# Attention heads scored two steps ahead of their weighted sums, in a post-norm transformer layer

**Profiler page.** How to read it: one execution, slowest core, us unless ns; L and a number is a source line. 1 busy time by engine, 2 the same in 40 slices (tenths; PEclk the granted TensorE clock), 3 DMA queues, 4 the chain that set the end, 5 groups by cost and what they waited for, 6 DMA issues and landing times.

```text
span 1411.3 us, 22736 instructions
## 1 busy us (share of the span) xinstructions
PE 1261.6 (89%) x6134; PEld 990.2 (70%) x6134; DVE 1045.7 (74%) x2305; ACT 915.7 (65%) x1717; POOL 295.4 (21%) x444
## 2 busy tenths in 40 slices
PE   9999999998887888877898679889788789999998
PEld 7888888887665666655687456656566568888886
DVE  7888888887888888887466688888888566554324
ACT  6877877777778778786354587787787435332222
POOL 0000000002332333332200323323333210122212
PEclk9999999999999999998999899999999989999999
DMA  5666665556778778775521688787787543412002
GB/s 192 214 204 203 224 208 191 177 197 165 181 163 185 176 164 187 173 170 122 189 88 49 156 210 182 164 186 174 163 190 170 136 124 113 163 34 65 12 0 90
DMA packets 375239, 217.25 MB, mean 154 GB/s; under 512 B 279360, under 2 KB 326160, under 8 KB 375200
## 3 DMA queue, kind: packets, MB, share of 16 engines
q1 hardware_dynamic: 374592, 215.21, 58.6%
q0 software_dynamic: 320, 1.05, 0.2%
q10 hardware_dynamic: 288, 0.52, 0.1%
HBM read 111.86 MB, written 37.75 MB: 106 GB/s over the span
## 4 chain that ended last, share of the span: by engine, by line
PE 48%; issue 32%; POOL 13%; DVE 3%; POOLq 1%; ACT 1%; DMA 1%; SPq 1%; DVEq 0%; ACTq 0%
PE bank L1745 9%; PE bank L1746 9%; PE bank L1747 9%; PE bank L1802 7%; PE bank L1803 7%; PE bank L1804 7%; POOL qk_lo L665 6%; POOL w_lo L682 4%; POOL neg_max L677 3%; DMA xraw<-xT 1%; POOLq L676 1%; DMA w_stage<-wv 0%; DVE xc_lo L1274 0%; PE bank L1767 0%; SPq L434 0%
## 5 line engine op out<-in xcount | busy, mean ns | idle before, releaser
L1500 DVE SCALAR_TENSOR_TENSOR pieces<-slots,inv_sum,pieces 128x512 f16<-128x512 f32 x256 | 229.0, 914 | 74.6 <-ACT pieces L972 69.6
L963 ACT ACTIVATE slots<-slots,neg_max,rq 128x512 f32<-128x512 f32 x256 | 205.5, 803 | 102.7 <-POOL neg_max L677 102.7
L972 ACT ACTIVATE pieces<-slots,inv_sum 128x512 f16<-128x512 f32 x256 | 176.2, 712 | 49.1 <-DVE inv_sum L1494 49.1
L665 POOL TENSOR_TENSOR qk_lo<-kbuf,qk_hi 128x512 fp32r<-128x512 f32 x64 | 95.9, 1499 | 509.3 <-ACT qk_hi L833 505.4
L1483 DVE CUSTOM_DVE_ANT_0 slots<-bank,rk_rows 128x512 f32<-128x512 f32 x256 | 162.6, 680 | 0.0
L1917 PE MATMUL bank<-w_hi,xT_hi 128*128 128x256 f32 x512 | 130.7, 287 | 17.9 <-DVE w_hi L1168 16.8
L1918 PE MATMUL bank<-w_hi,xT_lo 128*128 128x256 f32 x512 | 130.4, 286 | 0.0
L1802 PE MATMUL bank<-xc_hi,ws_hi 128*128 128x512 f32 x310 | 121.7, 393 | 0.8 <-ACT c_out L805 0.8
L1803 PE MATMUL bank<-xc_lo,ws_hi 128*128 128x512 f32 x310 | 120.6, 389 | 0.0
L1804 PE MATMUL bank<-xc_hi,ws_lo 128*128 128x512 f32 x310 | 120.6, 389 | 0.0
L682 POOL TENSOR_TENSOR w_lo<-w_stage,w_hi 128x512 fp32r<-128x512 f32 x64 | 85.7, 1358 | 139.7 <-DVE w_hi L1168 139.7
(11 more groups left out here) (229 smaller groups left out, 3197.5 us busy)
## 6 DMA issues: line engine op xcount, KB each, us to landing
kq_scratch<-c_out SPq DMA_DIRECT2D x128, 256.0 KB, 2.7
w_stage<-wv SPq DMA_DIRECT2D x48, 512.0 KB, 4.2
kbuf<-kq_scratch SPq DMA_DIRECT2D x64, 256.0 KB, 3.5
qbuf<-kq_scratch SPq DMA_DIRECT2D x64, 256.0 KB, 3.1
w_stage<-wo SPq DMA_DIRECT2D x32, 512.0 KB, 3.6
ws_stage<-wq SPq DMA_DIRECT2D x16, 512.0 KB, 4.4
ws_stage<-wk SPq DMA_DIRECT2D x15, 512.0 KB, 3.9
gu_stage<-gate_w SPq DMA_DIRECT2D x5, 512.0 KB, 4.2
```

The costliest lines, as they stand in the source:

```text
L665: nc.gpsimd.tensor_tensor(qk_lo[e][:, 1, :], kbuf[:, e, :], f(qk_hi[e][:, 1, :]), ALU.subtract)\
L963: nc.scalar.activation(slots[:, s, :], slots[:, s, :], ACT.Exp, bias=neg_max[:, s:s + 1], scale=rq[:, TC * of + c:TC * of + c + 1], accum_ ...
L972: nc.scalar.activation(pieces[e][:, c, 0:S], slots[:, s, :], ACT.Copy, scale=inv_sum[:, s:s + 1])\
L1500: nc.vector.scalar_tensor_tensor(pieces[e][:, c, S:2 * S], slots[:, s, :], inv_sum[:, s:s + 1], pieces[e][:, c, 0:S], ALU.mult, ALU.subtra ...
```

**Old kernel.**

- time, median of 3 runs: 1411.41 us (1411.39 to 1412.33)
- profiled execution, its own time: 1413.09 us
- profiled execution, span of the core: 1411.3 us
- PE busy: 1261.6 us (89%)
- DVE busy: 1045.7 us (74%)
- ACT busy: 915.7 us (65%)
- POOL busy: 295.4 us (21%)

**Reference program.**

```python
q = rms_norm(x @ Wq + bq, gq); k = rms_norm(x @ Wk + bk, gk); v = x @ Wv + bv   # INNER = 4096
attn = softmax(einsum('bhqd,bhkd->bhqk', q, k) / sqrt(128))
out = einsum('bhqk,bhkd->bhqd', attn, v)        # heads joined, then @ Wo + bo
x = layernorm(x + attention(x))
x = layernorm(x + ffn(x))                       # silu(gate) * up, then down, each with a LoRA of rank 16
```

**Modification.** Scores of head h+2, not h+1, are made in the step of head h; the weighted sum of head h follows them directly, and the values come last. ScalarE and VectorE make chunks 2 and 3 of the pieces of head h+1 at the beginning of step h, and chunks 0 and 1 of head h+2 in its second half. The loads of q and k run one head earlier. The transposes remain one for each chunk; their order on the queue is changed, half a head at a time between the loads. The first two heads and the last ones of each batch get steps of their own (cut here).

```diff
 (SyncE)
+                def step_loads(hh, e, p=None, more=True):
+                    transpose_p(h0 + hh + 1, 1 - e, 1)
+                    if p is not None:
+                        load_w(0, use0(b, "attend") + 2 + p, wv_v[:, :, bass.ds(p * W2 + 2 * W2, W2)])
+                    if more:
+                        next_qk(hh + 5, 1 - e)
+                    transpose_p(h0 + hh + 2, e, 0)
 
                 def pair_loads(p):
-                    load_w(0, use0(b, "attend") + 2 + p, wv_v[:, :, bass.ds(p * W2 + 2 * W2, W2)])
-                    sp.wait_ge(k_ready, h0 + 2 * p + 3)
-                    load_k(b, 2 * p + 4, 0)
-                    sp.wait_ge(q_ready, h0 + 2 * p + 3)
-                    load_q(b, 2 * p + 4, 0)
-                    for half in range(2):
-                        transpose_p(h0 + 2 * p + 1, 1, half)
...
+                    step_loads(2 * p, 0, p)
+                    step_loads(2 * p + 1, 1)
 (GpSimd)
-                with pool.Fori(0, PAIRS - 1) as p:
-                    for e in range(2):
-                        hh = 2 * p + e
-                        pool.wait_ge(s_done, TC * (h0 + hh + 1))
-                        k_low(h0 + hh + 2, e)
-                        for c in range(TC):
-                            neg_maxima(h0 + hh + 1, 1 - e, c)
-                    for part in range(2):
-                        wv_low(use0(b, "attend") + p + 2, part)
+                def step(hh, e, use=None, more=True):
+
+                    for c in range(TC):
+                        if use is not None and c < 2:
+                            wv_low(use, c)
+                        neg_maxima(h0 + hh + 2, e, c)
+                    if more:
+                        k_low(h0 + hh + 3, 1 - e)
 (ScalarE)
+                def next_qk(hh, e, pair):
+                    act.wait_ge(s_done, TC * (h0 + hh - 1))
+                    qk_high(hh, e, 0, pair)
+                    qk_high(hh, e, 1, pair)
...
+                def head_step(hh, e, pair, more=True, next_heads=True, early=None):
 
                     h = h0 + hh
                     if e == 0:
                         v_high(pair, 1)
...
+                    p_high(h + 1, 1 - e, 2)
+                    p_high(h + 1, 1 - e, 3)
+                    if more:
+                        exps(h + 2, e, 0)
...
+                    if more:
+                        exps(h + 2, e, 1)
+                    if next_heads:
+                        next_qk(hh + 3, 1 - e, pair + 1 + e)
+                    if more:
+                        exps(h + 2, e, 2)
+                        p_high(h + 2, e, 0)
+                        exps(h + 2, e, 3)
...
+                    if e and more:
                         act.wait_ge(pT_used, TC * h + 4)
                         v_high(pair + 1, 0)
-                    p_high(h + 1, 1 - e, 2)
-                    p_high(h + 1, 1 - e, 3)
+                    if more:
+                        p_high(h + 2, e, 1)
                     store_o(h, e, hh)
 (VectorE)
+                def head_step(hh, e, pair, use=None, more=True, next_q=True, between=()):
+
+                    h = h0 + hh
+                    if use is not None:
+                        next_wv(use, pair)
+                    if more:
+                        scale_scores(h + 2, e, 0)
                     if e == 0:
                         v_low(pair, 1)
...
+                    p_low(h + 1, 1 - e, 2)
+                    if more:
+                        scale_scores(h + 2, e, 1)
+                    p_low(h + 1, 1 - e, 3)
...
+                    if more:
+                        scale_scores(h + 2, e, 2)
+                        scale_scores(h + 2, e, 3)
+                    if next_q:
+                        q_low(h + 3, hh + 3, 1 - e)
+                    if more:
+                        invert_sums(h + 2, e, 0)
+                        p_low(h + 2, e, 0)
...
-                    invert_sums(h + 1, 1 - e, 1)
-                    if e:
+                    if e and more:
                         v_low(pair + 1, 0)
-                    p_low(h + 1, 1 - e, 2)
-                    p_low(h + 1, 1 - e, 3)
+                    if more:
+                        p_low(h + 2, e, 1)
+                        invert_sums(h + 2, e, 1)
 (TensorE)
-                def head_step(h, e, last, pair, fillers):
+                def head_step(h, e, more, pair, fillers):
...
-                    if not (last and e):
+                    if more:
                         for c in range(TC):
-                            scores(h + 1, 1 - e, c)
-                    for work in fillers:
-                        work()
+                            scores(h + 2, e, c)
                     for j in range(TC):
                         if e == 0 and j % 2 == 0:
                             pe.wait_ge(v_ready, 2 * pair + j // 2 + 1)
                         weighted(h, pair, e, j)
+                    for work in fillers:
+                        work()
```

More of the change, by code:

```diff
@@ L532, in _ @@
                     sp.wait_ge(xT_ready, KC)
-                    for half in range(2):
-                        transpose_p(h0, 0, half)
                 for e in range(2):
@@ L541, in _, with next_qk @@
                         load_w(0, use0(b, "attend") + 1, wv_v[:, :, W2:2 * W2])
-                if b == 0:
-                    for half in range(2):
-                        transpose_p(h0, 0, half)
-                def pair_loads(p):
-                    load_w(0, use0(b, "attend") + 2 + p, wv_v[:, :, bass.ds(p * W2 + 2 * W2, W2)])
-                    sp.wait_ge(k_ready, h0 + 2 * p + 3)
-                    load_k(b, 2 * p + 4, 0)
-                    sp.wait_ge(q_ready, h0 + 2 * p + 3)
-                    load_q(b, 2 * p + 4, 0)
-                    for half in range(2):
-                        transpose_p(h0 + 2 * p + 1, 1, half)
[L554 to L559, removed]
+                def next_qk(hh, e):
+                    sp.wait_ge(k_ready, h0 + hh - 1)
+                    load_k(b, hh, e)
+                    sp.wait_ge(q_ready, h0 + hh - 1)
+                    load_q(b, hh, e)
+                transpose_p(h0, 0, 0)
+                next_qk(4, 0)
+                transpose_p(h0, 0, 1)
+                transpose_p(h0 + 1, 1, 0)
+                def step_loads(hh, e, p=None, more=True):
[5 more added lines that the diff above has]
+                    transpose_p(h0 + hh + 2, e, 0)
+                def pair_loads(p):
+                    step_loads(2 * p, 0, p)
+                    step_loads(2 * p + 1, 1)
                 if b:
@@ L565, in _ @@
                         sp.dma_start(x1_dram[c * P:(c + 1) * P, :], res_a[:, c, :]).then_inc(x1_out[0], 16)
-                with sp.Fori(2 * b, PAIRS - 2) as p:
+                with sp.Fori(2 * b, PAIRS - 3) as p:
                     pair_loads(p)
+                step_loads(HEADS - 6, 0, PAIRS - 3)
+                step_loads(HEADS - 5, 1, None, False)
+                transpose_p(h0 + HEADS - 3, 1, 1)
                 load_wo(b, 0)
-                for hh in (HEADS - 3, HEADS - 2, HEADS - 1):
-                    for half in range(2):
-                        transpose_p(h0 + hh, hh % 2, half)
+                transpose_p(h0 + HEADS - 2, 0, 0)
+                transpose_p(h0 + HEADS - 2, 0, 1)
+                transpose_p(h0 + HEADS - 1, 1, 0)
+                transpose_p(h0 + HEADS - 1, 1, 1)
                 load_wo(b, 1)
@@ L693, in _ @@
                         neg_maxima(0, 0, c)
-                for part in range(2):
-                    wv_low(use0(b, "attend") + 1, part)
-                with pool.Fori(0, PAIRS - 1) as p:
-                    for e in range(2):
-                        hh = 2 * p + e
-                        pool.wait_ge(s_done, TC * (h0 + hh + 1))
-                        k_low(h0 + hh + 2, e)
-                        for c in range(TC):
-                            neg_maxima(h0 + hh + 1, 1 - e, c)
-                    for part in range(2):
-                        wv_low(use0(b, "attend") + p + 2, part)
-                for c in range(TC):
-                    neg_maxima(h0 + HEADS - 1, 1, c)
+                k_low(h0 + 2, 0)
+                for c in range(TC):
+                    neg_maxima(h0 + 1, 1, c)
+                def step(hh, e, use=None, more=True):
+                    for c in range(TC):
+                        if use is not None and c < 2:
[3 more added lines that the diff above has]
+                        k_low(h0 + hh + 3, 1 - e)
+                with pool.Fori(0, PAIRS - 2) as p:
+                    step(2 * p, 0, use0(b, "attend") + p + 1)
+                    step(2 * p + 1, 1)
+                step(HEADS - 4, 0, use0(b, "attend") + PAIRS - 1)
+                step(HEADS - 3, 1, None, False)
+                for part in range(2):
+                    wv_low(use0(b, "merge"), part)
                 for e in range(2):
@@ L1007, in _ @@
                         ln_root(act, 0, c)
-                for c in range(TC):
```

(130 more changed lines are left out.)

**Effect.** Change in run time: +2.6%.

The changed kernel takes 1447.81 us (median of 4 runs, 1446.26 to 1450.34), the kernel before 1411.87 us beside it: a ratio of 1.0255, 95% interval 1.0236 to 1.0273. It is slower, by 36 us.

What follows compares the result with a forecast made beforehand. VectorE was to bound the heads at 9.02 us, plus 0.6 us allowance: 9.6 us, not 10.46. Saving 0.85 us on some 60 heads gives 51 us, less 2 us for batch starts: 1411 - 49 = 1362 us, range 1330 to 1400.

Steps and rivals of the forecast that it cites:

- TensorE's wait of 1.53 us a head for the transposes: In each attention head, TensorE's wait before the weighted sum was to go nearly whole, from a head of 10.46 us.
- 0.6 us a head for the hand-offs between the engines: Allowance per attention head for alternating ScalarE and VectorE work and nearly full DMA, giving 9.6 us a head.
- VectorE was to be the bound: In the attention heads, VectorE's busy time of 9.02 us a head was to exceed the 8.93 us left without the wait.
- the strongest way to a slower end: ScalarE and VectorE wait for each other at every chunk: 10.9 us a head, 1439 us; chance of slower 0.11.
- The longer start of each batch: At the start of the batches, the change was to cost 2 us, taken off the 51 us saved.
- The lead was to save 0.85 us on each of some 60 heads: Scoring two heads ahead was to shorten attention heads from 10.46 to 9.6 us, 51 us saved in all.

**Why the prediction was wrong.**

The forecast was 1362 us, 49 us faster; measured were 1447.8 us, 36 us slower than the 1411.9 us of before. The main cause is the order in which the change puts the work on VectorE. With two things mended there and nothing else touched (the inversion of a head's sums ahead of q's low part, and the four scalings of scores in a row and not with low pieces between them) the changed kernel took 1350.3 us, 97 us less, and was 61 us faster than before. The kernel before had both in this better order already; the change gave it up.

- TensorE's wait of 1.53 us a head for the transposes was to go nearly whole. This was right. TensorE's waits of 24.9 us in 16 heads for transposes are no longer among those of the changed kernel, over the same 170 us. But its waits for VectorE's low parts of q and v came in their place, 34.4 us in 15 heads, so the gain didn't reach the head time. With VectorE's order mended they were 21.7 us in 17.5 heads.
- The prediction allowed 0.6 us a head for the hand-offs between the engines and came to 9.6 us a head. This is the step that failed. The 0.6 us stood for these hand-offs and for the nearly full DMA engines, on top of VectorE's 9.02 us. A head took 11.48 us (22.96 us a pair), 2.46 us above the 9.02; it had taken 10.48. ScalarE's waits for row maxima and for inverted sums rose from 4.5 to 6.1 us a pair, the larger part of the 2.0 us by which the pair grew. The prediction looked at each engine's busy time and took the rest as a small lump; it did not walk once through both engines' lists side by side. That walk would have found the two places: the inversion, ready with the second exp, now stands behind an operation that waits for two more of ScalarE's; and the second scaling stands behind a low piece of another head, 0.75 us long, and 1.84 us where GpSimd works beside it. Mended each by itself they gave 55 us (1392.7 us) and 62 us (1385.4 us), each more than the whole loss; together 97 us.
- VectorE was to be the bound, at 9.02 us a head. The bound was never reached. VectorE was busy 8.64 us a head of 11.48 (17.28 us in a pair of 22.96 us). Even the fastest order tried, the one of 1350.3 us, ran at 9.80 us a head (19.59 us a pair), with VectorE busy for 8.74 us and ScalarE still waiting 1.5 us.
- As the strongest way to a slower end the prediction named ScalarE and VectorE waiting for each other at every chunk, 1439 us. The way was the right one, and its chance of 0.11 was too small. That 1439 us lies near the measured 1447.8 us is in part luck, for its term was the wrong one: VectorE's wait for pieces did not double (0.95 to 1.17 us a head); it was ScalarE's waits for maxima and inversions, both behind VectorE's work, that grew.
- The longer start of each batch was to cost 2 us in all. The start cost 6.3 us once, but the last heads of the batches took 8.6 and 7.2 us less and the stretch between the batches 4.8 us less. This was not foreseen. Together it took back some 14 us of a loss that is 49 us over the steady heads (24.3 and 24.8 us from a batch's first stored head to the step of head 28).
- The lead was to save 0.85 us on each of some 60 heads. Of the two-step lead itself this was not far off. With VectorE's order mended, the stretches from the first stored head to the step of head 28 took 266.1 and 267.9 us in place of 286.5 and 288.0, 0.7 us a head less; the rest of the 61 us came from the ends. That its 1350.3 us lies 12 us from the forecast is no proof of the forecast's sum: the bound that the sum names was not reached in that kernel either.

That the place of the inversion is a cost of its own, not one of the two-step lead, was shown on the kernel before: with its inversion put behind q's low part, and no other change, it took 1481.4 us, 70 us more.

GpSimd's low part of Wv, which runs in the change between the maxima of an even step, stretches a low piece on VectorE from 0.75 to 1.84 us. Put later, it made the changed kernel 29 us faster (1419.1 us); with VectorE's order mended the same move made it 16 us slower (1366.1 against 1350.3 us), and TensorE then waited 11.1 us in 170 for that low part. The four scalings in a row undo the stretching too: with them alone the low pieces went from a mean of 874 ns back to 748, so a part of their 62 us, by an estimate from the lengths of even and odd steps somewhat under half, is the collision. Beside them the later low part of Wv meets the low pieces again (883 ns in the mean). So whether the one or the other place collides hangs on VectorE's order, and of the 16 us the new collision and TensorE's wait were not told apart. What an order for GpSimd better than either would give was not tried; nor was TensorE's order of values and weighted sums changed in any run, so what it is worth in itself stays open.

TensorE's granted clock was 1.00 in 830 to 1000 us of the kernels with the scalings in a row, 0.95 before and 0.94 in the changed kernel. In the kernel before, two heads took 20.95 us at 1.00 and 20.91 us at 0.92, so there the clock didn't set the time of the heads. Whether the shorter heads of 9.80 us would be longer at a lower clock is not shown: in the stretches of them that were read the clock was 1.00 throughout.

**What to carry to other kernels.**

When a change makes room in time (a longer lead, one more buffer), the streams of the engines are rewritten too, and an engine that works in order gives the room back wherever an operation that is ready stands behind one that waits, or that is not urgent. Before such a change is judged, walk through one period of the two busiest engines and note for each operation what it waits for and when that is ready: put first what another engine is waiting for, and last what has slack. Small operations (here two of 0.16 us) decide as much by their place as large ones do. And costs of place do not add: a move that gains in one order can lose in the next.

**What the runs showed of the hardware that was not expected.**

VectorE and GpSimd held each other up for whole operations where both read from SBUF, even very small ones. In the timeline of the changed kernel a multiplication of row maxima, 128x1 and 0.19 us elsewhere, is stretched by a low piece on VectorE, and later a low piece by GpSimd's low part of Wv:

```profile
883.77 0.75 DVE L1520 SCALAR_TENSOR_TENSOR pieces<-slots,inv_sum,pieces 128x512 f16<-128x512 f32 x1
883.85 0.72 POOL L684 TENSOR_TENSOR neg_max<-row_max,neg_rq 128x1 f32<-128x1 f32 x1 [5.00 <-DVE row_max L1503]
...
895.83 1.84 DVE L1520 SCALAR_TENSOR_TENSOR pieces<-slots,inv_sum,pieces 128x512 f16<-128x512 f32 x1
895.85 1.26 POOL L689 TENSOR_TENSOR w_lo<-w_stage,w_hi 128x512 fp32r<-128x512 f32 x1
```

The first piece ends at 884.52 and the multiplication at 884.57; the second piece ends 0.56 us behind GpSimd's operation. GpSimd's multiplications had a mean of 366 ns in the changed kernel and 190 ns before. A tiny operation of VectorE is held up as well. In the changed kernel with VectorE's order mended, the first operation of the inversion, 128x2, took 1.26 us and not 0.16 beside GpSimd's low part of k, and ended 0.03 us behind it:

```profile
886.13 1.56 POOL L672 TENSOR_TENSOR qk_lo<-kbuf,qk_hi 128x512 fp32r<-128x512 f32 x1 [0.20 <-ACT qk_hi L845]
...
886.46 1.26 DVE L1511 TENSOR_SCALAR inv_sum<-row_sum 128x2 f32<-128x2 f32 x1
```

The Trainium skill, page SBUF — State Buffer, section Who interferes with whom, states that only the port pair shared by these two engines contends, and that it is an exclusive lock. These rows agree, but for the second piece: it ended 0.56 us behind GpSimd's operation, where it takes 0.75 us alone. The scalings, which read their scores from PSUM, were not stretched: 680 ns in the mean before and 685 ns after.

Such a lock would also tell why, with VectorE's order mended, the first operation of the inversion has a mean of 697 ns, where it had 159 in the changed kernel: being earlier, it now meets GpSimd's low part of k. This was read from the rows and not tested by a run.
